# Order of loads, gathers and first reductions in a ternary feed-forward kernel on one core

## The chip, the cores and the metric

The kernel runs on one core of a Trainium2 chip. The metric is the device time of one execution in microseconds (us). Three executions of the kernel before took 71.70, 72.16 and 72.17 us; the median is 72.16 us.

## The reference

The inputs are x (32 x 32 x 256, float32), 32 condition indices, a table of 200 matrices of 32 x 32, three weight matrices of 1024 x 256 values each (w1, w2 and, turned, w3), and three gain vectors g1, g2, g3. Cut to what matters, and with x read as 1024 tokens of 256 features, it computes:

```
xc  = einsum('bct,bcd->bdt', x, cond_w[itok])           # mixes the 32 channels of each batch entry
wq  = round(tanh(w / (mean|w| + 1e-8))) * arctanh(mean|w|)       # for w1, w2, w3
lin(x, w, g) = act_quant(rmsnorm(x, g)) @ wq.T          # act_quant: 127 steps to the row's peak
h   = silu(lin(xc, w1, g1)) * lin(xc, w2, g2)
out = x + lin(h, w3, g3)
```

Each weight matrix needs the mean of its absolute values before any of it can be rounded, so a whole matrix must be in memory, summed and averaged before its tanh starts.

## The kernel before

The 1024 tokens are 8 tiles of 128, handled as 4 pairs. Each engine has one list of work, written out by hand; an engine takes its list strictly in order, and semaphores join the lists.

**SyncE (SP)** issues all bulk loads (`load_w(m, h)` is half h of matrix m, 512 KB; `load_x(p)` is one pair of tiles, 256 KB; `load_g12`, two gain vectors copied to every partition, 128 KB each; `load_g3`, 512 KB). Before the change it waits for nothing until the last of them (lines 190 to 201).

**GpSimd (POOL)** makes constants and issues eight gathers (`gather(t)`, line 242), an indirect DMA each: 128 rows of 32 floats of the condition table for one tile of tokens. Each pair of tiles needs two gathers. `make_ident` makes the identity for the transposes; `minus_one` is an operand of `arctanh`.

**VectorE (DVE)** and **ScalarE (ACT)** each sum the absolute values of one half of w1 and of w2 (`abs_sum_half`, lines 486 and 371); ACT sums both halves of w3. **TensorE (PE)** adds these up over the partitions (`total(m)`, line 737), DVE forms the mean and its inverse (`mean(m)`, lines 502 to 505), and ACT applies tanh with that inverse as its scale and rounds (`tanh(m)`, line 376). PE turns the rounded matrix (`w_turn`, line 767), and ACT and DVE copy it out of PSUM (`keep_w`).

For a pair p of token tiles DVE multiplies the gathered rows into block diagonals (`diagonal(p)`, line 495, waiting for both gathers of the pair), PE multiplies x by them (`condition(p)`, line 747), ACT sums squares (`x_squares(p)`, line 387), DVE applies the gains (`x_gains(p)`, line 539, which waits for both sums of squares of the pair), takes the peak (`x_peak_of(p)`, line 544) and forms the scales (`x_scales(p)`, lines 551 to 556). After that, from `hidden(0)` (line 573) on, the eight tiles go through the two up projections, the gate, the gain, the rounding and the down projection.

Three pieces of the lists matter here beside those in the diff. PE's begins `total(0)`, `condition(0)`, `w_turn(0, 0)`, `condition(1)`, `total(1)`, `total(2)`, `w_turn(0, 1)`, `w_turn(1, 0)`. ACT's goes on, behind `x_squares(0)`, with `keep_w(0, 0)`, `abs_sum_half(2, 0)`, `x_squares(1)`, `abs_sum_half(2, 1)`, `tanh(1)`. DVE's goes on, behind `mean(1)`, with `x_gains(1)`, `x_scales(0)`, `x_peak_of(1)`, `x_scales(1)`, `mean(2)`, `diagonal(2)`. Neither PE's list nor these stretches are changed.

Of the kernel before, what the change touches and what calls it, by code (L numbers as in the profile page):

```python
# [39 lines left out]
def adaln_ffn(nc, x, cond, cond_w, w1, g1, w2, g2, w3, g3, out):  # L40
    ctx = ExitStack()
    with ctx:
# [6 lines left out]
        def sem(name):  # L49
            return ctx.enter_context(nc.semaphore(name))  # L50
# [20 lines left out]
        minus_one = sb("minus_one", [P, 3])  # L71
# [63 lines left out]

        group_made, part_made, ones_made, ident_made = sem("group_made"), sem("part_made"), sem("ones_made"), sem("ident_made")
        blocks_made, roots_made, lift_made = sem("blocks_made"), sem("roots_made"), sem("lift_made")
        cond_cast, chan_made, idx_summed, idx_ready, diag_ready = sem("cond_cast"), sem("chan_made"), sem("idx_summed"), sem("idx_ready"), sem("diag_ready")

        abs_a, abs_v, tot_ready, mean_step, inv_ready, mean_ready = sem("abs_a"), sem("abs_v"), sem("tot_ready"), sem("mean_step"), sem("inv_ready"), sem("mean_ready")  # L140
# [22 lines left out]
        @block.sync  # L163
        def _(sp):
            def load_w(m, h):
                n = w_sb[m].shape[1] // 2
                sp.dma_start(w_sb[m][:, h * n:(h + 1) * n, :], w_rows[m][:, h * n:(h + 1) * n, :]).then_inc(w_in[m][h], 16)

            def load_x(p):
                sp.dma_start(x_sb[:, 2 * p:2 * p + 2, :], x_rows[:, 2 * p:2 * p + 2, :]).then_inc(x_in[p], 16)  # L170

            def turn(t):
                sp.wait_ge(hr_ready, t + 1)
                if t >= TURNED:
                    sp.wait_ge(y_ready, t - TURNED + 1)
                sp.dma_start_transpose(hr_t[:, t % TURNED], hr[:, t % 2]).then_inc(ht_in[t % TURNED], 16)

            def store(t):
                sp.wait_ge(out_ready, t + 1)
                sp.dma_start(out_rows[:, t, :], x_sb[:, t, :]).then_inc(stored, 16)  # L180

            sp.dma_start(cond_i[:], cond.rearrange("(t b) -> b t", b=PER_TILE), allow_slow_non_contiguous=True).then_inc(cond_in, 16)
            def load_g12():
                for k, g in enumerate((g1, g2)):
                    sp.dma_start(g12[:, k, :], g.partition_broadcast(P)).then_inc(g12_in, 16)

            def load_g3():
                sp.dma_start(g3_all[:], g3.partition_broadcast(P)).then_inc(g3_in, 16)

            load_w(0, 0)  # L190
            load_w(0, 1)
            load_w(1, 0)
            load_x(0)
            load_w(1, 1)
            load_g12()
            load_x(1)
            load_w(2, 0)
            load_w(2, 1)
            load_x(2)
            load_x(3)  # L200
            load_g3()
            turn(0)
            turn(1)
            turn(2)
            turn(3)
            store(0)
            store(1)
            turn(4)
            turn(5)
            store(2)  # L210
            store(3)
            store(4)
            store(5)
            store(6)
            store(7)
            sp.wait_ge(stored, 16 * TILES)

        @block.gpsimd
        def _(pool):
# [18 lines left out]
            def gather(t):  # L238

                if t == 0:  # L240
                    pool.wait_ge(idx_ready, 1)
                pool.indirect_dma_start(cw_rows[:, t, :], None, cond_rows,  # L242
                                        bass.IndirectOffsetOnAxis(ap=row_idx[:, t:t + 1].bitcast(UINT32), axis=0)
                                        ).then_inc(cw_in[t // 2], 16)

            def make_ident():
                pool.memset(ident[:], 0.0).then_inc(ident_made, 1)
                pool.wait_ge(ident_made, 1)
                pool.affine_select(out=ident[:], in_=ident[:], compare_op=ALU.not_equal, fill=1.0, base=0,
                                   pattern=[[-1, P]], channel_multiplier=1).then_inc(ident_made, 1)  # L250

            def make_roots():
                pool.memset(roots[:, 0, :], 0.5).then_inc(roots_made, 1)
                pool.memset(roots[:, 1, :], -0.5).then_inc(roots_made, 1)
                pool.memset(minus_one[:], -1.0).then_inc(roots_made, 1)
                pool.memset(halves[:, 0:2], 0.5 * FLOOR_STEP).then_inc(roots_made, 1)
                pool.memset(halves[:, 2:3], 0.5 * FLOOR_STEP / UNIT).then_inc(roots_made, 1)

# [4 lines left out]
            def x_roots(p):  # L263

                if p == 0:
                    pool.wait_ge(roots_made, 5)
                pool.wait_ge(xss_ready, 2 * (p + 1))
                pool.tensor_scalar(x_base[:, p, :], x_ss[:, p, :], FLOOR_STEP ** 2 / FEAT, FLOOR_STEP ** 2 * EPS,
                                   ALU.mult, ALU.add).then_inc(xbase_ready, 1)
                pool.wait_ge(xbase_ready, p + 1)  # L270
                pool.tensor_tensor(x_root[:, p], x_base[:, p, :].unsqueeze(1).to_broadcast([P, 2, 2]), roots[:], ALU.pow).then_inc(xroot_ready, 1)
# [15 lines left out]

            def arctanh():

                pool.wait_ge(roots_made, 5)  # L290
                pool.wait_ge(u_ready, 1)
                pool.tensor_scalar(u_less, u, 1.0, -1.0, ALU.mult, ALU.add).then_inc(lg_step, 1)
                pool.wait_ge(lg_step, 1)
                pool.tensor_tensor(over, y, u_less, ALU.subtract).then_inc(lg_step, 1)
                pool.tensor_tensor(inv_u, u, minus_one[:], ALU.pow).then_inc(lg_step, 1)
                pool.wait_ge(lg_step, 3)
                pool.tensor_tensor(more, over, inv_u, ALU.mult).then_inc(lg_step, 1)
                pool.wait_ge(lg_step, 4)
                pool.wait_ge(log_done, 1)
                pool.tensor_tensor(total, log_u[:], more, ALU.add).then_inc(lg_step, 1)  # L300
                pool.wait_ge(lg_step, 5)
                pool.tensor_tensor(atanh[:], total, halves[:], ALU.mult).then_inc(atanh_ready, 1)
# [21 lines left out]
            make_roots()  # L324
            gather(0)
            gather(1)
            gather(2)
            make_ident()
            gather(3)
            gather(4)  # L330
            gather(5)
            gather(6)
# [32 lines left out]
        def _(act):  # L365
            nc.scalar.preload_act_table_set("silu_and_others")

            def abs_sum_half(m, h):
                n = w_sb[m].shape[1] // 2
                act.wait_ge(w_in[m][h], 16)  # L370
                act.activation(abs_values[:, 2 * m + h].rearrange("p (a b) -> p a b", a=n), w_sb[m][:, h * n:(h + 1) * n, :], ACT.Abs,  # L371
                               accum_out=abs_sum[:, 2 * m + h:2 * m + h + 1]).then_inc(abs_a, 1)

            def tanh(m):
                act.wait_ge(inv_ready, m + 1)
                act.activation(w_int[m][:], w_sb[m][:], ACT.Tanh, scale=inv_mean[:, m:m + 1]).then_inc(w_rounded, 1)  # L376
# [50 lines left out]
                act.activation(hr[:, t % 2], hg[:, t % 2], ACT.Copy, scale=h_scale[:, r:r + 1], bias=LIFT).then_inc(hr_ready, 1)  # L427

            abs_sum_half(0, 0)
            abs_sum_half(1, 0)  # L430
            tanh(0)
            x_squares(0)
            keep_w(0, 0)
            abs_sum_half(2, 0)
# [37 lines left out]
        def _(dve):  # L472
# [9 lines left out]
            def abs_sum_half(m, h):  # L482

                n = w_sb[m].shape[1] // 2
                dve.wait_ge(w_in[m][h], 16)
                dve.tensor_reduce(abs_sum[:, 2 * m + h:2 * m + h + 1], w_sb[m][:, h * n:(h + 1) * n, :], AX.XY, ALU.add,  # L486
                                  apply_absolute_value=True).then_inc(abs_v, 1)

            def diagonal(p):

                t = slice(2 * p, 2 * p + 2)
                if p == 0:
                    dve.wait_ge(blocks_made, 3)
                dve.wait_ge(cw_in[p], 32)
                dve.tensor_tensor(cw_diag[:, t].rearrange("p t (b d) -> p t b d", b=PER_TILE),  # L495
                                  cw_rows[:, t].unsqueeze(2).to_broadcast([P, 2, PER_TILE, CHAN]),
                                  blocks[:].unsqueeze(1).to_broadcast([P, 2, PER_TILE, CHAN]), ALU.mult).then_inc(diag_ready, 1)
# [44 lines left out]
            def x_peak_of(p):  # L542
                dve.wait_ge(xg_ready, 2 * (p + 1))
                dve.tensor_reduce(x_peak[:, p], xg[:, p], AX.X, ALU.max,  # L544
                                  apply_absolute_value=True).then_inc(xpeak_ready, 1)
# [88 lines left out]
                dve.tensor_copy(hr_t[:, t % TURNED], t_ps[t % 2][:, :].bitcast(INT16).rearrange("p (j n) -> p j n", j=KH)).then_inc(hq_ready, 1)  # L634

            abs_sum_half(0, 1)
            diagonal(0)
            mean(0)
            abs_sum_half(1, 1)
            diagonal(1)  # L640
            x_gains(0)
            x_peak_of(0)
            mean(1)
            x_gains(1)
            x_scales(0)
# [268 lines left out]
```

## Time and profile before

| | |
|---|---|
| time, three executions | 71.70, 72.16, 72.17 us, median 72.16 |
| span of the profiled execution, first to last instruction | 68.9 us, 3.3 us under the median time |
| DVE busy | 52.7 us, 76% of the span |
| ACT busy | 47.0 us, 68% |
| POOL busy | 46.5 us, 68% |
| PE busy | 44.3 us, 64% |
| DMA busy | over 90% of 16 engines in most slices from 3.4 to 17.2 us |

Spans and starts below are counted from the first instruction of the profiled execution. What lies outside the span (3.3 us against the median) is part of the time and holds no instruction of the kernel.

### The profile page before, as it was taken

What the parts mean: (1) busy time and instruction counts of PE and PEld (TensorE: products, weight loads), DVE (VectorE), ACT (ScalarE), POOL (GpSimd) and SP (SyncE); (2) the same over time, 40 slices, a digit from 0 to 9 for tenths busy, and PEclk for the clock granted to TensorE, in tenths of its full rate; (3) what the DMA queues carried; (4) which work ended last, traced back from release to release, by engine and by line L of the source; (5) the groups of instructions that cost most, each with busy time, mean ns of one, the idle gap of its engine ahead of it and who ended that gap; (6) DMA issues with size and microseconds to landing.
All of it is one profiled execution on the core that took longest, in us unless ns stands there. A gap on an engine that the chain in (4) does not pass through costs nothing.

```text
span 68.9 us, 978 instructions
## 1 busy us (share of the span) xinstructions
PE 44.3 (64%) x270; PEld 26.8 (39%) x270; DVE 52.7 (76%) x107; ACT 47.0 (68%) x72; POOL 46.5 (68%) x78
## 2 busy tenths in 40 slices
PE   0300230989466999669646967989999520998940
PEld 0200220657356885123514352243635400656620
DVE  0200602739899879999999999999999999998830
ACT  5206150879999999889996798999994897060000
POOL 5677688675276675789988769999698399800000
PEclk9999999999996589999999999999999999559999
DMA  0499999999100000000000007434272096902222
GB/s 0 85 369 363 351 297 326 421 366 342 47 0 0 0 0 0 10 0 5 0 5 0 0 0 152 93 65 97 55 141 88 27 131 120 261 4 76 75 77 76
DMA packets 11705, 7.79 MB, mean 113 GB/s; under 512 B 6836, under 2 KB 11316, under 8 KB 11700
## 3 DMA queue, kind: packets, MB, share of 16 engines
q1 hardware_dynamic: 11444, 7.60, 39.1%
q0 software_dynamic: 256, 0.13, 0.7%
q8 instruction: 2, 0.03, 0.2%
q14 instruction: 3, 0.02, 0.1%
HBM read 5.11 MB, written 1.05 MB: 89 GB/s over the span
## 4 chain that ended last, share of the span: by engine, by line
DVE 31%; PE 19%; DMA 16%; issue 13%; ACT 11%; POOL 4%; DVEq 0%; POOLq 0%
DMA cw_rows<-in_L_cond_weights,row_idx 9%; DVE hid L573 8%; PE y_ps L847 8%; ACT w_int L376 6%; DVE h_peak L582 5%; DMA hr_t<-hr 5%; PE t_ps L767 4%; DVE xg L539 3%; DVE x_peak L544 3%; ACT abs_values L371 3%; DVE w_t L526 3%; PE y_ps L790 2%; DMA cond_i<-in_itok_B 2%; POOL h_root L313 2%; PE y_ps L747 2%
## 5 line engine op out<-in xcount | busy, mean ns | idle before, releaser
L322 POOL TENSOR_TENSOR hg<-hid,g_all 128x1024 f32<-128x1024 f32 x7 | 16.5, 2364 | 2.5 <-ACT hr L427 1.8
L427 ACT ACTIVATE hr<-hg,h_scale 128x1024 int16<-128x1024 f32 x7 | 8.0, 1147 | 4.1 <-DVE h_scale L596 4.1
L573 DVE SCALAR_TENSOR_TENSOR hid<-v_ps,x_deq,gate 128x1024 f32<-128x1024 f32 x8 | 10.2, 1278 | 0.0
L242 POOL DMA_INDIRECT cw_rows<-in_L_cond_weights,row_idx x8 | 7.9, 984 | 3.0 <-issue 2.2
L847 PE MATMUL y_ps<-w_t,hr_t 128*128 128x256 f16 x64 | 9.8, 305 | 0.0
L582 DVE TENSOR_REDUCE h_peak<-hg 128x1 f32<-128x1024 f32 x8 | 9.6, 1204 | 0.0
L798 PE MATMUL a_ps<-w_t,xq_t 128*128 128x512 bf16 x32 | 8.2, 380 | 1.6 <-DVE xq_t L562 0.9
L798 PE MATMUL v_ps<-w_t,xq_t 128*128 128x512 bf16 x32 | 8.3, 381 | 1.1 <-DVE hid L573 0.9
L411 ACT ACTIVATE gate<-a_ps,x_deq 128x1024 f32<-128x1024 f32 x8 | 8.8, 1106 | 0.1
L419 ACT ACTIVATE h_sq_junk<-hid 128x1024 bf16<-128x1024 f32 x8 | 8.4, 1045 | 0.6 <-DVE hid L573 0.6
L376 ACT ACTIVATE w_int<-w_sb,inv_mean 128x2048 int16<-128x2048 f32 x3 | 6.0, 1995 | 2.8 <-DVE inv_mean L504 2.8
L371 ACT ACTIVATE abs_values<-w_sb 128x1024 bf16<-128x1024 f32 x4 | 4.2, 1054 | 5.1 <-DMA w_sb<-in_L_ffn_w 5.1
L847 PEld LDWEIGHTS y_ps<-w_t,hr_t 128*128 128x128 f16 x64 | 6.3, 108 | 2.2 <-issue 0.2
L737 PE MATMUL v_ps<-abs_sum,ones 128*128 128x1 f32 x12 | 2.4, 300 | 6.5 <-DVE abs_sum L486 5.0
L313 POOL TENSOR_TENSOR h_root<-h_base,roots 128x2 f32<-128x2 f32 x8 | 5.6, 697 | 0.7
L747 PE MATMUL a_ps<-x_sb,cw_diag 128*128 128x256 f32 x8 | 4.1, 674 | 2.8 <-DVE cw_diag L495 2.8
L495 DVE TENSOR_TENSOR cw_diag<-cw_rows,blocks 128x256 f32<-128x256 f32 x4 | 1.8, 455 | 4.9 <-DMA cw_rows<-in_L_cond_weights,row_idx 4.9
L767 PE MATMUL t_ps<-ident,w_int 128*128 128x128 f16 x48 | 4.3, 249 | 1.8 <-ACT w_int L376 1.8
L737 PEld LDWEIGHTS v_ps<-abs_sum,ones 128*128 128x128 f32 x12 | 2.5, 277 | 6.8 <-issue 5.1
L798 PEld LDWEIGHTS a_ps<-w_t,xq_t 128*128 128x128 bf16 x32 | 2.8, 97 | 5.9 <-ACT gate L411 3.5
L486 DVE TENSOR_REDUCE abs_sum<-w_sb 128x1 f32<-128x1024 f32 x2 | 2.4, 1214 | 3.4 <-DMA w_sb<-in_L_ffn_w 3.4
L845 PE MATMUL y_ps<-lifted,tiny 1*128 1x256 f16 x8 | 2.3, 290 | 4.1 <-DMA hr_t<-hr 3.0
(87 smaller groups left out, 91.5 us busy)
## 6 DMA issues: line engine op xcount, KB each, us to landing
w_sb<-in_L_ffn_w SPq DMA_DIRECT2D x6, 512.0 KB, 6.7
x_sb<-in_x SPq DMA_DIRECT2D x4, 256.0 KB, 8.7
out<-x_sb SPq DMA_DIRECT2D x8, 128.0 KB, 1.8
g_all<-in_L_ffn_g SPq DMA_DIRECT2D x1, 512.0 KB, 10.4
g<-in_L_ffn_g SPq DMA_DIRECT2D x2, 128.0 KB, 7.4
cw_rows<-in_L_cond_weights,row_idx POOLq DMA_INDIRECT x8, 5.8
hr_t<-hr SPq DMA_TRANSPOSE x6, 3.1
cond_i<-in_itok_B SPq DMA_DIRECT2D x1, 0.1 KB
```

What stands on the lines that cost most here:

```text
L242: pool.indirect_dma_start(cw_rows[:, t, :], None, cond_rows, bass.IndirectOffsetOnAxis(ap=row_idx[:, t:t + 1].bitcast(UINT32), axis=0)).th ...
L313: pool.tensor_tensor(h_root[:, r], h_base[:, r:r + 1].to_broadcast([P, 2]), roots[:, :, 0], ALU.pow).then_inc(hroot_ready, 1)
L322: pool.tensor_tensor(hg[:, t % 2], hid[:, t % 2], g3_all[:], ALU.mult).then_inc(hg_ready, 1)
L376: act.activation(w_int[m][:], w_sb[m][:], ACT.Tanh, scale=inv_mean[:, m:m + 1]).then_inc(w_rounded, 1)
L411: act.activation(gate[:, t % 2], a_ps[:], ACT.Silu, scale=x_deq[:, t // 2, 0, t % 2:t % 2 + 1]).then_inc(gate_ready, 1)
L419: act.activation(h_sq_junk[:, t % 2], hid[:, t % 2], ACT.Square, accum_out=h_ss[:, r:r + 1]).then_inc(hss_ready, 1)
L427: act.activation(hr[:, t % 2], hg[:, t % 2], ACT.Copy, scale=h_scale[:, r:r + 1], bias=LIFT).then_inc(hr_ready, 1)
L573: dve.scalar_tensor_tensor(hid[:, t % 2], v_ps[:], x_deq[:, t // 2, 1, t % 2:t % 2 + 1], gate[:, t % 2], ALU.mult, ALU.mult).then_inc(hid_ ...
L582: dve.tensor_reduce(h_peak[:, r:r + 1], hg[:, t % 2], AX.X, ALU.max, apply_absolute_value=True).then_inc(hpeak_ready, 1)
L767: last = pe.transpose(t_ps[h][:, o:o + P], v.bitcast(FP16), ident[:])
L798: last = pe.matmul(out_ps[:, n * HALF:(n + 1) * HALF], xq_t[:, which, c, t * P:(t + 1) * P], w_t[which][:, c, n * HALF:(n + 1) * HALF], st ...
L847: last = pe.matmul(y, hr_t[:, t % TURNED, j, :].bitcast(FP16), w_t[2][:, j, :], start=False, stop=(j == KH - 1))
```

## The change

SP now issues w1 and the first pair of x, then waits until POOL has issued two gathers, goes on with the gains, w2 and the second pair of x, waits until four gathers are issued, and goes on with the rest. POOL signals with two small memsets, which are the former memset of `minus_one` cut in two; `make_ident` moves behind the fourth gather. ACT's `tanh(0)` moves ahead of `abs_sum_half(1, 0)`. On DVE `mean(0)` moves ahead of `diagonal(0)`, and `x_gains(0)` and `x_peak_of(0)` move ahead of `abs_sum_half(1, 1)` and of `diagonal(1)`.

```diff
@@ SyncE @@
             load_w(0, 0)
             load_w(0, 1)
+            load_x(0)
+            sp.wait_ge(gathers_begun, 1)
+            load_g12()
             load_w(1, 0)
-            load_x(0)
+            load_x(1)
             load_w(1, 1)
-            load_g12()
-            load_x(1)
+            sp.wait_ge(gathers_begun, 2)
             load_w(2, 0)
+            load_x(2)
             load_w(2, 1)
-            load_x(2)
             load_x(3)
             load_g3()
@@ GpSimd @@
-                pool.memset(minus_one[:], -1.0).then_inc(roots_made, 1)
...
-                    pool.wait_ge(roots_made, 5)
+                    pool.wait_ge(roots_made, 4)
...
-                pool.wait_ge(roots_made, 5)
+                pool.wait_ge(roots_made, 4)
+                pool.wait_ge(gathers_begun, 2)
...
             gather(0)
             gather(1)
+            pool.memset(minus_one[:, 0:1], -1.0).then_inc(gathers_begun, 1)
             gather(2)
+            gather(3)
+            pool.memset(minus_one[:, 1:3], -1.0).then_inc(gathers_begun, 1)
             make_ident()
-            gather(3)
             gather(4)
@@ ScalarE @@
             abs_sum_half(0, 0)
+            tanh(0)
             abs_sum_half(1, 0)
-            tanh(0)
             x_squares(0)
@@ VectorE @@
             abs_sum_half(0, 1)
+            mean(0)
             diagonal(0)
-            mean(0)
+            x_gains(0)
             abs_sum_half(1, 1)
+            x_peak_of(0)
             diagonal(1)
-            x_gains(0)
-            x_peak_of(0)
             mean(1)
             x_gains(1)
```

## Rows read from the trace of the kernel before

**Rows 1.** Chain that ended last, 0 to 36 us: start us, us, what.
```profile
5.33 6.12 DMA cw_rows<-in_L_cond_weights,row_idx
17.53 0.76 ACT x_sq_junk L387 x4
19.32 1.90 ACT w_int L376
```

**Rows 2.** Timeline of DVE: start us, us, engine, line, operation, tiles, [idle before <-releaser].
```profile
6.85 1.22 DVE L486 TENSOR_REDUCE abs_sum<-w_sb 128x1 f32<-128x1024 f32 x1 [3.36 <-DMA w_sb<-in_L_ffn_w]
11.55 0.43 DVE L495 TENSOR_TENSOR cw_diag<-cw_rows,blocks 128x256 f32<-128x256 f32 x1 [3.48 <-DMA cw_rows<-in_L_cond_weights,row_idx]
11.89 0.15 DVE L502 TENSOR_SCALAR eps_mean<-v_ps 128x1 f32<-128x1 f32 x1
12.21 1.21 DVE L486 TENSOR_REDUCE abs_sum<-w_sb 128x1 f32<-128x1024 f32 x1
14.85 0.43 DVE L495 TENSOR_TENSOR cw_diag<-cw_rows,blocks 128x256 f32<-128x256 f32 x1 [1.43 <-DMA cw_rows<-in_L_cond_weights,row_idx]
15.20 1.28 DVE L539 TENSOR_TENSOR xg<-a_ps,g 128x512 f32<-128x512 f32 x2
16.51 1.22 DVE L544 TENSOR_REDUCE x_peak<-xg 128x4 f32<-128x1024 f32 x1
18.03 0.16 DVE L502 TENSOR_SCALAR eps_mean<-v_ps 128x1 f32<-128x1 f32 x1 [0.30 <-PE v_ps L737]
```

**Rows 3.** Timeline of ACT, same columns.
```profile
12.27 2.00 ACT L376 ACTIVATE w_int<-w_sb,inv_mean 128x2048 int16<-128x2048 f32 x1 [2.77 <-DVE inv_mean L504]
14.18 0.36 ACT L387 ACTIVATE x_sq_junk<-a_ps 128x256 bf16<-128x256 f32 x1
18.18 1.05 ACT L371 ACTIVATE abs_values<-w_sb 128x1024 bf16<-128x1024 f32 x1
19.21 2.00 ACT L376 ACTIVATE w_int<-w_sb,inv_mean 128x2048 int16<-128x2048 f32 x1
```

**Rows 4.** Timeline of PE, same columns.
```profile
8.21 0.98 PE L737 MATMUL v_ps<-abs_sum,ones 128*128 128x1 f32 x4 [5.01 <-DVE abs_sum L486]
12.03 2.07 PE L747 MATMUL a_ps<-x_sb,cw_diag 128*128 128x256 f32 x4 [2.83 <-DVE cw_diag L495]
15.33 2.08 PE L747 MATMUL a_ps<-x_sb,cw_diag 128*128 128x256 f32 x4
17.20 0.79 PE L737 MATMUL v_ps<-abs_sum,ones 128*128 128x1 f32 x4
```

**Rows 5.** Timeline of POOL, same columns: second gather, fourth gather.
```profile
5.33 0.95 POOL L242 DMA_INDIRECT cw_rows<-in_L_cond_weights,row_idx x1 [0.30 <-issue]
8.57 0.96 POOL L242 DMA_INDIRECT cw_rows<-in_L_cond_weights,row_idx x1 [0.38 <-issue]
```

**Rows 6.** Gathers, issue start to landing: the second alone, then all eight.
```profile
DMA to landing us min/median/max: 6.1/6.1/6.1
...
DMA to landing us min/median/max: 5.1/5.8/6.4
```

**Rows 7.** Timeline of SP, same columns: the two gain loads of load_g12.
```profile
3.86 1.41 SPq L185 DMA_DIRECT2D g<-in_L_ffn_g x2
```

**Rows 8.** Six weight loads, issue start to landing: all; then the last, issued at 6.3.
```profile
DMA to landing us min/median/max: 4.1/6.7/9.4
...
w_sb<-in_L_ffn_w SPq DMA_DIRECT2D x1, 512.0 KB, 9.4
```

**Rows 9.** Instructions of line 747: duration ns min/median/max, first and last start us, form.
```profile
L747 PE MATMUL a_ps<-x_sb,cw_diag x8: 634/634/795, 12.0 to 16.8; 128*128 128x256 f32 x8
L747 PE MATMUL y_ps<-x_sb,cw_diag x8: 379/379/743, 24.0 to 26.4; 128*128 128x256 f32 x8
```

**Rows 10.** Stretches: length, busy PE, PEld, DVE, ACT, POOL (instructions), PEclk, DMA, GB/s.
```profile
3.40:7.50 4.10, 0.00 (x0) 0.00 (x0) 0.74 (x2) 1.15 (x2) 3.10 (x3) 1.00 1.07 361
18.00:21.20 3.20, 1.04 (x12) 0.90 (x12) 3.07 (x10) 3.20 (x6) 2.14 (x4) 1.00 0.00 1
22.00:23.00 1.00, 1.00 (x12) 0.89 (x11) 0.90 (x5) 0.98 (x4) 0.70 (x2) 0.50 0.00 0
15.50:29.00 13.50, 10.77 (x68) 8.14 (x68) 12.21 (x31) 13.44 (x27) 8.29 (x19) 0.87 0.15 51
29.50:53.00 23.50, 19.30 (x122) 9.35 (x121) 23.27 (x38) 21.60 (x28) 20.84 (x23) 1.00 0.25 51
```

More of the change, by code:

```diff
@@ L137, in adaln_ffn @@
         blocks_made, roots_made, lift_made = sem("blocks_made"), sem("roots_made"), sem("lift_made")
+        gathers_begun = sem("gathers_begun")
         cond_cast, chan_made, idx_summed, idx_ready, diag_ready = sem("cond_cast"), sem("chan_made"), sem("idx_summed"), sem("idx_ready"), sem("diag_ready")
```

## The prediction

> **What bounds the kernel now.** I read the chain of waits first, then the timelines of the engines around its early links, then what each DMA took to land, and last the busy times of long stretches. The chain shows a gather on the path for 6.12 us (5.33 to 11.46), and later tanh of w2 from 19.32 [rows 1]. DVE shows why: `diagonal(0)` starts at 11.55 after 3.48 us idle for its gathers, and `mean(0)` stands behind it at 11.89 [rows 2], although PE had the total of w1 at 8.21 + 0.98 = 9.19 [rows 4]. ACT idles 2.77 us for that mean and starts tanh of w1 at 12.27 [rows 3]. The second wait for gathers ends with `diagonal(1)` at 14.85 [rows 2]. From there one chain runs: `condition(1)` at 15.33 for 2.08 us [rows 4], `x_squares(1)` 0.76 us [rows 1], the last sum of w3 at 18.18 and tanh of w2 at 19.21 [rows 3]. Behind it there is no slack: ACT is busy 13.44 of the 13.5 us to 29.0, and DVE 23.27 of 23.5 us from 29.5 to 53 [rows 10]. So a shift of `diagonal(1)` and tanh of w2 is a shift of the end. The question is when `diagonal(1)` starts.
>
> **mean(0) and tanh(0) earlier.** On DVE `mean(0)` now follows the sum of w1's half (6.85 to 8.07) and waits only for the total at 9.19. From total to mean I take the gap of the second mean, 17.20 + 0.79 = 17.99 to 18.03, 0.04 us [rows 2, 4]; from mean to tanh 12.27 - 11.89 = 0.38 [rows 2, 3]. Tanh of w1 starts at 9.61, 2.66 us earlier. ACT's next instruction starts 14.18 - 12.27 = 1.91 later [rows 3], at 11.52. The load of w1 is first in the queue before and after, so this does not move.
>
> **The sum of w2's first half behind tanh.** It costs 19.21 - 18.18 = 1.03 us [rows 3] and ends at 12.55, then `x_squares(0)` 0.76 us [rows 1] plus 0.05 to release DVE: 13.36. Before, this sum lay under ACT's idle time ahead of tanh; now it stands between tanh and `x_squares(0)`.
>
> **x_gains(0) and x_peak_of(0) ahead of diagonal(1).** This is the step that I price highest. `x_gains(0)` waits for `x_squares(0)`, so DVE stands still from about 10 to 13.36, and then does three pieces ahead of `diagonal(1)`: gains 16.51 - 15.20 = 1.31, sum 1.21, peak 1.22 [rows 2], together 3.74. `diagonal(1)` starts at 17.10 instead of 14.85: **+2.25 us**. Whether gathers three and four come early no longer matters: the fourth moves from 8.57 [rows 5] to about 7.9, and lands by 7.9 + 6.4 = 14.3 even with the slowest landing [rows 6], 2.8 us before DVE asks. Before, gains and peak (2.5 us) were hidden in DVE's wait for `condition(1)` and the total of w2, which ended at 18.03 [rows 2]; that wait is now empty, since PE takes `condition(1)` ahead of the total. ACT then idles for `x_squares(1)`.
>
> **The loads.** The second gather's instruction ends at 5.33 + 0.95 = 6.28 [rows 5], the signal follows at about 6.4. SP then spends 1.41 us on the two gain loads [rows 7], so w2's first half is issued at about 7.85 instead of 2.3. What it takes to land lies between the fastest weight load, 4.1, and the slowest, 9.4 [rows 8]; it is nearest to the first, since the queue has nearly drained (1.25 MB at 361 GB/s [rows 10] is 3.5 us of traffic). That gives 11.95, and ACT asks at 11.52: +0.4, or nothing if it lands 0.4 us faster. The second half of w2 (about 14) is asked for by DVE at 14.7: hidden by that stall. W3's first half is asked for after `keep_w(0, 0)`, at 14.3 or later; its last half after `x_squares(1)` at about 20. From the signal to that half 2.75 MB flow, 7.6 us at 361 GB/s, so it lands near 17: hidden by the 2.25 us step, and late next if that step were absent. The second wait of SP costs nothing: the signal comes at 8.9, SP gets there at 9.3.
>
> **The first two gathers.** Bulk ahead of them shrinks, but they are issued at the same times. The second landed 6.1 us after its start [rows 6]; the fastest of all took 5.1, at the end of the traffic. By these it lands between 5.33 + 5.1 = 10.4 and 11.4; below nothing shown. `condition(0)` follows `diagonal(0)` by 12.03 - 11.55 = 0.48 and takes 2.07 [rows 2, 4], so `x_squares(0)` could start at 13.0 to 14.0, against 12.55 from ACT's own list: +0.4 to +1.45. This and the late w2 overlap, they do not add; with both at their near ends +0.4, with both better 0. I take +0.2.
>
> The first two gathers show 6.1 us, with DMA full at 361 GB/s [rows 6, 10]. The Trainium skill, page "DMA: Bandwidth & Descriptors", section "Anatomy of one DMA — SWDGE (gpsimd) path", gives such a DMA a fixed cost of about 2.0 us; by that, as an estimate, the second would be there by 8.3, and the sum would be +2.25 without the 0.2.
>
> **Small edits.** One memset is cut in two, each about 0.1 us in POOL's list; the moved `make_ident` is wanted by PE's transposes only after 12 us and is ready by 9.5. `arctanh`'s new wait was met 14 us before. All at nothing, hidden by gathers five to eight, which are asked for after 21 us.
>
> **The sum.** +2.25 + 0.2 = +2.45 us on a span of 68.9, thus 71.35. The time holds 3.3 us beside the span, at the median of 72.16; the forecast is **74.6 us**.
>
> **Rival A: the gathers land as late as before.** Then `diagonal(0)` waits to 11.4, the loads are held back for nothing, `x_squares(0)` starts at 14.0, and `diagonal(1)` moves by 2.25 + 1.45 = 3.7: 75.9 us. For it: the gather issued last, when traffic was thin, still took 5.1 us [rows 6]. Against: the bulk that stood in front is gone by about 7.5. Beside it stands a rule of the Trainium skill, page "DMA: Bandwidth & Descriptors", section "Queues, rings and completion order": an engine takes turns between its queues packet by packet. By that rule bulk in another queue hardly holds a gather up, and emptying it gains little. Chance 0.2.
>
> **Rival B: TensorE at its upper clock in condition(1).** The same four matmuls take 634 ns each at 12 to 17 us and 379 later [rows 9], and after PE was busy 1.04 of 3.2 us the granted clock fell to 0.50 (1.2 GHz), up from 1.00 (2.4 GHz) before [rows 10]. In the new order PE idles about 4 us ahead of `condition(1)`, which speaks for the slow figure. If it ran at 379, 4 x 0.255 = 1.0 us comes off: +1.45, 73.6 us. Chance 0.15.
>
> **Rival C: faster, since weights and not diagonal(1) release tanh of w2.** Decides if `diagonal(1)` starts by about 14, that is, if DVE does not stand before `x_gains(0)`. Then w3's last half at about 17.1 is the gate: its sum 1.03, tanh at 18.2 instead of 19.21, -1.0: 71.2 us. For it: gathers are indeed the wait in the chain [rows 1], and tanh of w1 gains 2.66 us. Against: DVE takes its list in order, and `x_gains(0)` needs tanh, a sum and the squares of ACT first. Chance 0.06.
>
> **Rival D: nothing to tell.** The 2.45 us would have to come back from the some 3 us that ACT idles ahead of `x_squares(1)`, or behind 29 us, where DVE has 0.23 us idle in the following 23.5 [rows 10]. About 72.2 us. Chance 0.06.
>
> **How the numbers follow.** The forecast has 0.53. Its own range is 74.1 to 75.1 (0 to 0.4 for loads and gathers, 0.3 for what the clock does to PE behind it). The range to A's far side and down to B's is 73.2 to 76.2; it leaves out C, D and the tails. Changes under 1% (0.7 us) can't be told from none, as the three runs spread over 0.5 us. Slower: the forecast, A and B, 0.88; faster: C, 0.06; the same: D, 0.06.
>
> **What would show it.** On DVE: `mean(0)` at 9.2, an idle stretch ended by ACT's squares ahead of `x_gains(0)` at 13.4 to 13.8, `diagonal(1)` at 17.1 to 17.6 without a wait for its gathers. On ACT: tanh of w1 at 9.6, an idle stretch of some 3 us before `x_squares(1)`, tanh of w2 at 21.4 to 21.7. If `diagonal(0)` starts past 11, it is A; if the matmuls of `condition(1)` show 379 ns, B; if `diagonal(1)` is late and the end is not, the shift was not carried, and my reading of the slack is wrong.

## The result, and the profile after

The kernel after takes 75.69 us in the median of four runs (75.17 to 76.26), against 72.16 us before: 3.5 us slower by the medians. Executions of one kernel fall into a faster and a slower state; every ratio below compares the faster ones alone, so it can differ from that of the medians by over 1%. The ratio is 1.053 here, with a 95% interval of 1.044 to 1.061. The forecast was 74.6 us, 2.45 us slower. The direction and the wide range (73.2 to 76.2) held. The forecast's own range, 74.1 to 75.1, did not: the size was about 1.1 us short. On another chip, in the run `after_again` below, the same two kernels lay 4.5 us apart by the medians.

Each of the four executions of the kernel after takes 1.8 us more than its span (75.97 us for the profiled one, with a span of 74.2). If the same holds for the profiled execution of before, that one took about 70.7 us and was a quick one, 1.5 us under its median. That is why the two traces differ by 5.3 us and the medians by 3.5. The "3.3 us beside the span" of the sections above was thus a wrong reading. It also flattered the forecast: by its own sum the span was to be 71.35 us, and it is 74.2, 2.85 us more; that the time came within 1.1 us is in part luck.

The chain that ended last in the kernel after, in its first part (start us, us, what), answers to [rows 1]:

```profile
7.34 6.04 DMA w_sb<-in_L_ffn_w
13.40 1.15 ACT abs_values L376 x2
14.55 0.74 ACT x_sq_junk L392 x4
15.31 1.29 DVE xg L544 x2
16.60 1.13 DVE abs_sum L491
17.73 1.13 DVE x_peak L549
18.86 0.34 DVE cw_diag L500
```

Before, the chain ran through a gather. Now it runs through the load of w2's first half, ACT's sum and squares, and then the three pieces that stand ahead of `diagonal(1)` in DVE's list. The gains, the sum and the peak of the last rows are the forecast's step of 3.74 us, in the forecast's order; from the start of the first to the start of `diagonal(1)` they take 3.46 us in the timeline below.

The same engines in their timelines. First DVE, which answers to [rows 2]:

```profile
9.07 0.16 DVE L507 TENSOR_SCALAR eps_mean<-v_ps 128x1 f32<-128x1 f32 x1 [1.17 <-PE v_ps L742]
9.40 0.42 DVE L500 TENSOR_TENSOR cw_diag<-cw_rows,blocks 128x256 f32<-128x256 f32 x1
15.31 1.29 DVE L544 TENSOR_TENSOR xg<-a_ps,g 128x512 f32<-128x512 f32 x2 [5.49 <-ACT x_sq_junk L392]
16.52 1.21 DVE L491 TENSOR_REDUCE abs_sum<-w_sb 128x1 f32<-128x1024 f32 x1
17.64 1.21 DVE L549 TENSOR_REDUCE x_peak<-xg 128x4 f32<-128x1024 f32 x1
18.77 0.42 DVE L500 TENSOR_TENSOR cw_diag<-cw_rows,blocks 128x256 f32<-128x256 f32 x1
```

Then ACT, which answers to [rows 3]:

```profile
9.47 2.00 ACT L381 ACTIVATE w_int<-w_sb,inv_mean 128x2048 int16<-128x2048 f32 x1 [3.15 <-DVE inv_mean L509]
13.40 1.06 ACT L376 ACTIVATE abs_values<-w_sb 128x1024 bf16<-128x1024 f32 x1 [1.94 <-DMA w_sb<-in_L_ffn_w]
21.36 0.39 ACT L392 ACTIVATE x_sq_junk<-a_ps 128x256 bf16<-128x256 f32 x1 [3.02 <-PE a_ps L752]
23.12 2.00 ACT L381 ACTIVATE w_int<-w_sb,inv_mean 128x2048 int16<-128x2048 f32 x1
```

`diagonal(0)` no longer waits for its gathers. DVE stands idle 5.49 us ahead of `x_gains(0)`, `diagonal(1)` starts at 18.77 (before 14.85, +3.92), and tanh of w2 at 23.12 (before 19.21, +3.91). Where the 1.67 us against the forecast's 17.10 come from is in the second row of ACT: it asks for w2 at 11.46 and gets it at 13.40.

From issue to landing, for the second gather and for w2's first half, which answers to [rows 6, 8]:

```profile
DMA to landing us min/median/max: 2.3/2.3/2.3
...
w_sb<-in_L_ffn_w SPq DMA_DIRECT2D x1, 512.0 KB, 6.0
```

### The profile page after: what moved, and what is told of

Read it like the earlier page. It is cut to its first block, busy times and chain, and to the rows that moved or that the text cites. A ratio compares the mean times of both kernels' runs of the same rounds, so it can differ in the third digit from the quotient of the medians.

```text
span 74.2 us, 976 instructions
## 1 busy us (share of the span) xinstructions
PE 45.3 (61%) x267; PEld 28.1 (38%) x270; DVE 52.8 (71%) x107; ACT 47.1 (63%) x72; POOL 46.6 (63%) x79
## 4 chain that ended last, share of the span: by engine, by line
DVE 34%; PE 22%; DMA 16%; issue 12%; POOL 6%; ACT 5%; SPq 1%; DVEq 0%; POOLq 0%
DMA w_sb<-in_L_ffn_w 8%; DVE hid L578 7%; PE y_ps L852 7%; DMA hr_t<-hr 5%; DVE xg L544 5%; DVE h_peak L587 5%; DVE x_peak L549 4%; PE t_ps L772 3%; ACT abs_values L376 3%; POOL cw_rows L245 3%; PE a_ps L752 3%; PE y_ps L752 3%; DVE w_t L531 3%; PE y_ps L795 2%; ACT x_sq_junk L392 2%
## 5 line engine op out<-in xcount | busy, mean ns | idle before, releaser
L544 DVE TENSOR_TENSOR xg<-a_ps,g 128x512 f32<-128x512 f32 x4 | 2.6, 684 | 5.5 <-ACT x_sq_junk L392 5.5
L270 POOL TENSOR_SCALAR x_base<-x_ss 128x2 f32<-128x2 f32 x4 | 0.8, 192 | 7.5 <-ACT x_sq_junk L392 7.5
L742 PEld LDWEIGHTS v_ps<-abs_sum,ones 128*128 128x128 f32 x12 | 3.0, 326 | 6.5 <-issue 4.9
L752 PEld LDWEIGHTS a_ps<-x_sb,cw_diag 128*128 128x128 f32 x8 | 2.4, 326 | 8.0 <-DVE cw_diag L500 7.6
L772 PE MATMUL t_ps<-ident,w_int 128*128 128x128 f16 x48 | 4.8, 266 | 0.7 <-ACT w_int L381 0.7
```

The source lines that it names most:

```text
L752: last = pe.matmul(xc_ps[p][:, i, :], cw_diag[:, 2 * p + i, :], x_sb[:, 2 * p + i, :], start=True, stop=True)
L772: last = pe.transpose(t_ps[h][:, o:o + P], v.bitcast(FP16), ident[:])
```

## The experiments

Times of one table row come from the same chip. The medians are over all runs. Where there is no ratio, none was formed. "diag(1)" and "tanh(w2)" are starts in each profile, in us.

| kernel | time us | before, same chip | ratio (95% interval) | diag(1) | tanh(w2) |
|---|---|---|---|---|---|
| after | 75.69 | 72.16 | 1.053 (1.044 to 1.061) | 18.77 | 23.12 |
| only_lists | 74.95 | 71.19 | 1.058 (1.048 to 1.067) | 18.57 | 22.92 |
| only_loads | 73.81 | 71.19 | 1.041 (1.028 to 1.053) | 16.90 | 21.40 |
| gains_second | 75.02 | 71.19 | 1.047 (1.032 to 1.062) | 17.10 | 21.45 |
| diag_first | 73.79 | 71.19 | 1.031 (1.013 to 1.049) | 16.76 | 21.11 |
| after_again | 75.72 | 71.23 | 1.077 (1.066 to 1.088) | 18.66 | 23.01 |
| no_gate | 76.93 | 71.23 | 1.093 (1.080 to 1.106) | 19.86 | 24.21 |
| row_gains | 74.08 | 71.23 | | 16.94 | 21.28 |
| gains_early | 71.79 | 71.23 | | 14.11 | 18.47 |
| mean_tanh | 71.28 | 71.53 | 0.999 (0.993 to 1.005) | 14.91 | 19.01 |
| two_gates | 69.94 | 71.53 | 0.979 (0.972 to 0.985) | 11.45 | 17.50 |

**The two halves of the change, alone.** `only_lists` is the kernel before with this:

```diff
 ScalarE:  abs_sum_half(0, 0)
+          tanh(0)
           abs_sum_half(1, 0)
-          tanh(0)
 VectorE:  abs_sum_half(0, 1)
+          mean(0)
           diagonal(0)
-          mean(0)
+          x_gains(0)
           abs_sum_half(1, 1)
+          x_peak_of(0)
           diagonal(1)
-          x_gains(0)
-          x_peak_of(0)
```

> The loads and gathers of the kernel before, with the three moves in the lists of VectorE and ScalarE. Theory 1 (the order on VectorE and the late first half of w2 both make it slow): the first two gathers land at 11.4 us as before, condition(0) ends at 14.1, x_gains(0) starts at about 15.0, the sum of w2 and the peak follow, diagonal(1) starts at 18.6 to 18.8, about 3.8 us later than before, and the time is 3.5 to 4 us over the kernel before. Theory 2 (only the loads make it slow): within 1 us of before.

Measured: 74.95 against 71.19 us, +3.8 us. DVE in this kernel:

```profile
11.65 0.42 DVE L495 TENSOR_TENSOR cw_diag<-cw_rows,blocks 128x256 f32<-128x256 f32 x1 [2.19 <-DMA cw_rows<-in_L_cond_weights,row_idx]
18.57 0.41 DVE L495 TENSOR_TENSOR cw_diag<-cw_rows,blocks 128x256 f32<-128x256 f32 x1
```

Both rows are where Theory 1 put them. With late gathers the list order costs 3.72 us at `diagonal(1)`, more than the 2.25 of the forecast, since the squares cannot start before `diagonal(0)` at 11.65.

`only_loads` is the kernel after with those list moves undone.

> The loads, gathers and signals of the kernel after, with the lists of VectorE and ScalarE as before. Theory 1: the first gathers land at 7.7 us, but w2's first half lands at 13.4 and ScalarE's list has it ahead of tanh of w1, which starts at 14.5 instead of 9.5; tanh of w2 at 21 to 21.5, 2 us later than before, time 1.5 to 2.5 us over before. Theory 2 (only the loads make it slow): 3.5 us over before, as much as the whole change.

Measured: 73.81 us, +2.6 us, slightly over Theory 1's 1.5 to 2.5. So each half by itself makes the kernel slower, and they overlap: 3.8 + 2.6 = 6.4, while both together cost 3.5 us on one chip and 4.5 on another, by the medians. With the old lists the loads hurt because ACT's old list has the late w2 ahead of tanh of w1:

```profile
13.45 1.06 ACT L376 ACTIVATE abs_values<-w_sb 128x1024 bf16<-128x1024 f32 x1 [6.91 <-DMA w_sb<-in_L_ffn_w]
14.50 1.99 ACT L381 ACTIVATE w_int<-w_sb,inv_mean 128x2048 int16<-128x2048 f32 x1
```

**Which list move costs.** `mean_tanh` keeps `mean(0)` and `tanh(0)` early on the kernel before, and leaves gains and peak behind `diagonal(1)`.

```diff
 VectorE:  abs_sum_half(0, 1)
+          mean(0)
           diagonal(0)
-          mean(0)
           abs_sum_half(1, 1)
           diagonal(1)
           x_gains(0)
           x_peak_of(0)
```

> The kernel before with only mean(0) ahead of diagonal(0) and tanh(0) ahead of the first sum of w2; the gains and the peak stay behind diagonal(1), loads and gathers are those of before. Theory 1 (of the list moves only the gains and the peak ahead of diagonal(1) cost): tanh of w1 at 9.6 instead of 12.3, but the squares wait for diagonal(0), whose gathers land at 11.5, so they start at 14.1 as before, diagonal(1) at 14.9, within 0.4 us of before; the 3.8 us of only_lists are all from the gains and the peak. Rival (the sum of w2 behind tanh costs too): diagonal(1) past 15.5 or time over 0.8 us above before.

Measured: no change that can be told, ratio 0.999. Tanh of w1 starts at 9.63, 2.6 us earlier, and nothing comes of it, because the squares wait for `diagonal(0)`, at 11.86 behind its gathers. The 3.8 us of `only_lists` are thus the gains and the peak ahead of `diagonal(1)`.

`diag_first` is the kernel after with that one move undone.

```diff
           diagonal(0)
-          x_gains(0)
           abs_sum_half(1, 1)
-          x_peak_of(0)
           diagonal(1)
+          x_gains(0)
+          x_peak_of(0)
```

> The kernel after with VectorE's x_gains(0) and x_peak_of(0) put back behind the second sum of w2 and diagonal(1). Theory 1: the second sum of w2 now waits for its load (15.7 us) and diagonal(1) starts at 16.9 instead of 18.8, so 1.5 to 2 us under the kernel after, still 1.5 to 2 us over before. Rival (diagonal(1) is not what the end hangs on): no change against the kernel after.

Measured: 73.79 us, 2.6 us over before by the medians and 3.1% by the ratio, more than the 1.5 to 2 us of Theory 1; after costs 5.3% to 7.7%. The comparison with after is across chips, so the profile says it best: `diagonal(1)` at 16.76, 2.0 us earlier, as Theory 1 said, now behind the load of w2's second half:

```profile
15.63 1.22 DVE L491 TENSOR_REDUCE abs_sum<-w_sb 128x1 f32<-128x1024 f32 x1 [5.67 <-DMA w_sb<-in_L_ffn_w]
16.76 0.41 DVE L500 TENSOR_TENSOR cw_diag<-cw_rows,blocks 128x256 f32<-128x256 f32 x1
```

What is left is the loads.

**Why w2 lands late.** The kernel after moves 48, 139, 139 and 225 GB/s in the four microseconds from 7 on, where before moved 352, 346, 321 and 210. In that stretch the two gain loads run. Length of the stretch, then as in [rows 10]:

```profile
8.00:9.00 1.00, 0.94 (x4) 0.93 (x4) 0.00 (x0) 0.00 (x0) 1.00 (x3) 1.00 0.48 139
9.00:10.00 1.00, 0.16 (x2) 0.13 (x1) 0.71 (x4) 0.53 (x1) 0.47 (x3) 1.00 0.55 139
10.00:11.00 1.00, 1.00 (x3) 0.82 (x4) 0.00 (x0) 1.00 (x1) 0.86 (x1) 1.00 0.81 225
```

`gains_second` swaps two lines of SyncE in the kernel after:

```diff
-            load_g12()
             load_w(1, 0)
+            load_g12()
```

> The kernel after with one swap in SyncE's list: the two gain loads go behind the first half of w2. Theory 1 (the two loads that copy one row to all partitions run slowly and hold up w2 behind them): w2's first half lands at 10 to 11 us instead of 13.4, the squares start at 12.6, diagonal(1) at 17.1 to 17.5 instead of 18.8, unless the gains now land past 13.4; time 1.2 to 1.8 us under the kernel after. Rival (a queue that has drained is slow to start again, whatever is loaded): w2's first half still lands at 12.5 or later and the time falls by under 0.7 us.

The profile is Theory 1's: w2's first half takes 3.7 us to land instead of 6.0, is there at 10.1, and ACT no longer waits for it. `diagonal(1)` starts at 17.10, the figure of the forecast's sum without its loads term. That the two agree to the digit is chance, as a wait of 0.31 us for w2's second half, not in the sum, stands among the three pieces:

```profile
w_sb<-in_L_ffn_w SPq DMA_DIRECT2D x1, 512.0 KB, 3.7
```

```profile
13.24 1.29 DVE L544 TENSOR_TENSOR xg<-a_ps,g 128x512 f32<-128x512 f32 x2 [3.44 <-ACT x_sq_junk L392]
14.84 1.22 DVE L491 TENSOR_REDUCE abs_sum<-w_sb 128x1 f32<-128x1024 f32 x1 [0.31 <-DMA w_sb<-in_L_ffn_w]
17.10 0.42 DVE L500 TENSOR_TENSOR cw_diag<-cw_rows,blocks 128x256 f32<-128x256 f32 x1
```

The time did not settle it: 75.02 us, with runs from 74.05 to 75.65 us, and a ratio whose interval overlaps the one of after. That is less than the 1.2 to 1.8 us that Theory 1 had promised.

`row_gains` tests what about the gain loads is slow. Its gains are rows of w1 and w2, so they are not the right values.

```diff
-                sp.dma_start(g12[:, k, :], g.partition_broadcast(P))
+                sp.dma_start(g12[:, k, :], (w1, w2)[k][0:P, :])
```

> The kernel after with the two gain loads reading 128 different rows of w1 and of w2 instead of one row 128 times, same bytes and packets; the gains are thus not the right ones. Theory 1 (reading one row for all partitions is what is slow): both land by about 9.5 instead of 11.6, w2's first half at 10.7 to 11.2 instead of 13.4, diagonal(1) at 17.1 to 17.3, time 1.3 to 2 us under after. Rival (the queue is slow after it has drained, or the gathers three and four slow it): w2's first half still at 12.5 or later.

Measured: 74.08 us against 75.72 us of `after_again` on the same chip, -1.6 us, and no run of the one reaches into the other's (72.90 to 74.29, 75.39 to 75.96). The same 256 KB in the same place of the queue, read from 128 different rows each, and w2 lands in 4.1 us instead of about 6.0:

```profile
w_sb<-in_L_ffn_w SPq DMA_DIRECT2D x1, 512.0 KB, 4.1
```

```profile
16.94 0.41 DVE L500 TENSOR_TENSOR cw_diag<-cw_rows,blocks 128x256 f32<-128x256 f32 x1
```

So the 1.9 us that w2 lands sooner are the price of reading one row 128 times, and not of a queue that had drained. A part of the low rate is there without it: `row_gains` moves 199 and 201 GB/s in the two microseconds from 8 on, and 376 in the next, where after moves 225. Its DVE needs 16.94 - 13.48 = 3.46 us for gains, sum and peak, as in after, with no wait among them. `after_again` is the unchanged kernel after, beside the others of this chip:

> The kernel after, unchanged, as the measure for the others on the same chip. w2's first half lands at 13.2 to 13.5 us, diagonal(1) at 18.5 to 18.9, 3.5 to 4.2 us over before.

It took 75.72 us, with `diagonal(1)` at 18.66. It stood 4.5 us over the median of before on this chip, more than I had put down; by the ratio, 7.7%, it is more than twice the forecast's 2.45 us (3.4% of 72.16).

**What the waits of SyncE are worth.** `no_gate` is the kernel after without them:

```diff
-            sp.wait_ge(gathers_begun, 1)
...
-            sp.wait_ge(gathers_begun, 2)
```

> The kernel after without SyncE's two waits for the gathers; the order of the loads is that of after. Theory 1 (held-back bulk is what brings the gathers early, and costs w2 its place): the first two gathers land at 11 to 11.5 us again, w2's first half at about 10.5, the squares start at 14.1 because diagonal(0) is late, diagonal(1) at 18.3 to 18.8: as slow as after. Rival (queues take turns packet by packet, so bulk does not hold gathers up): the gathers land at 7.7 as in after, w2 at 9 to 10, diagonal(1) at 17.1, time 1.3 to 2 us under after.

Measured: 76.93 us, 1.2 us over `after_again`; the slowest run of that one, 75.96, is under the quickest here, 76.43. The second gather took longer than I expected of Theory 1, 7.5 us where it takes 2.3 behind SyncE's wait:

```profile
DMA to landing us min/median/max: 7.5/7.5/7.5
```

```profile
12.95 0.42 DVE L498 TENSOR_TENSOR cw_diag<-cw_rows,blocks 128x256 f32<-128x256 f32 x1 [2.85 <-DMA cw_rows<-in_L_cond_weights,row_idx]
19.86 0.41 DVE L498 TENSOR_TENSOR cw_diag<-cw_rows,blocks 128x256 f32<-128x256 f32 x1
```

The rival is out. The waits are the one part of the change that does its work, and they save 1.2 us as the other parts stand. About 0.5 us of the delay is there at ACT's first sum of w1, at 5.80 against 5.31 in `after_again`. By then the kernels do differ: here the gain loads are issued at 2.77. But in `gains_early` and `two_gates`, which issue them as early, that sum starts at 5.65 and 5.42, so how much of it belongs to the edit stays open.

**A version under both.** `gains_early` puts the slow gain loads in the pause ahead of the first wait, drops the second wait, and has DVE's list as in `diag_first`.

```diff
             load_x(0)
+            load_g12()
             sp.wait_ge(gathers_begun, 1)
-            load_g12()
             load_w(1, 0)
+            load_w(1, 1)
             load_x(1)
-            load_w(1, 1)
-            sp.wait_ge(gathers_begun, 2)
             load_w(2, 0)
-            load_x(2)
             load_w(2, 1)
+            load_x(2)
```

> Attempt at a version under both kernels: as after, but the gains are loaded ahead of the one wait of SyncE that is kept, w2's two halves follow it at once, and VectorE takes the second sum of w2 and diagonal(1) ahead of x_gains(0). If the gains' load fills the pause: the first gathers by 9.5, w2's halves at 10.5 and 12, diagonal(1) at 13.2 to 14, tanh of w2 no earlier than its last w3 half allows (about 17.5 to 18.5), time 0.5 to 1.5 us under before. If the gains' load holds the gathers up as the weights did: the first gathers at 10.5 or later, and the time within 1 us of before.

Measured: 71.79 us, with before at 71.23: no gain. The front worked only in part: the first gathers are there by 9.0, but the fourth takes 6.2 us again, and DVE gets it at 14.11. `hidden(0)` starts 0.75 us earlier than before. The trace shows those 0.75 us given back behind it, as told below.

`two_gates` gives gathers three and four an emptier queue too, and puts `diagonal(1)` right behind `diagonal(0)`. Against `gains_early`:

```diff
             load_g12()
             sp.wait_ge(gathers_begun, 1)
             load_w(1, 0)
-            load_w(1, 1)
             load_x(1)
+            sp.wait_ge(gathers_begun, 2)
+            load_w(1, 1)
             load_w(2, 0)
...
             diagonal(0)
+            diagonal(1)
             abs_sum_half(1, 1)
-            diagonal(1)
             x_gains(0)
             x_peak_of(0)
```

> Attempt under both kernels: w1, the first x and the gains, then the first wait; w2's first half and the second x, then the second wait; then the rest, w3 ahead of the later x. VectorE: mean(0), both diagonals, the second sum of w2, then gains and peak. Theory 1 (bulk ahead of a gather sets when it lands): gathers three and four land at 10.5 to 11.5 instead of 14.1 in gains_early, w2's second half at about 12.3, condition(1) right behind the turns of w1 at 13, tanh of w2 at 17.2 to 17.6, 1.5 us ahead of before, time 1 to 1.8 us under before. Rival (a later clock drop of TensorE in the tail eats it, as in gains_early): hidden(0) 1.5 us ahead of before but the time within 0.7 us of it.

Measured: 69.94 us, ratio 0.979: 1.6 us under before by the medians, and the quickest of all. It changes several things at once, and what each is worth was not measured. DVE, then ACT:

```profile
11.45 0.43 DVE L500 TENSOR_TENSOR cw_diag<-cw_rows,blocks 128x256 f32<-128x256 f32 x1 [1.39 <-DMA cw_rows<-in_L_cond_weights,row_idx]
13.42 1.22 DVE L491 TENSOR_REDUCE abs_sum<-w_sb 128x1 f32<-128x1024 f32 x1 [1.54 <-DMA w_sb<-in_L_ffn_w]
```

```profile
11.62 1.04 ACT L376 ACTIVATE abs_values<-w_sb 128x1024 bf16<-128x1024 f32 x1
12.66 0.36 ACT L392 ACTIVATE x_sq_junk<-a_ps 128x256 bf16<-128x256 f32 x1
17.50 1.99 ACT L381 ACTIVATE w_int<-w_sb,inv_mean 128x2048 int16<-128x2048 f32 x1
```

The fourth gather takes 3.6 us instead of 6.2; ACT goes from tanh of w1 through sum and squares without a stop. W2's second half lands at 13.4, a microsecond later than I expected, behind the pause of the second wait, and is covered by ACT's work.

## Why the prediction was right, and where it fell short

**mean(0) and tanh(0) earlier:** right. 9.07 and 9.47 against 9.23 and 9.61.

**x_gains(0) and x_peak_of(0) ahead of diagonal(1), +2.25 us:** right, and near in size. `gains_second` and `row_gains`, in which w2's first half is in time, have `diagonal(1)` at 17.10 and 16.94 against 17.10 worked out; `mean_tanh` beside `only_lists` shows that this move and no other of the lists costs. The three pieces were put at 3.74 us and take 3.46. I had added up their lengths, but each piece starts about 0.1 us before the one ahead of it ends.

**The loads and the first two gathers, +0.2 us together:** this is the step that failed. It was mis-sized and stood on the wrong rows. The gathers were priced at 5.1 to 6.1 us, and the second took 2.3; they cost nothing. W2 was priced at the 4.1 us of the fastest weight load, +0.4 at the most. It was issued at 7.34, 0.5 us sooner than forecast, and took 6.0: ACT waited 1.94 us for it. `x_gains(0)` starts at 15.31 instead of 13.36, +1.95 us, and with the 0.28 us of the pieces off, `diagonal(1)` is 18.77 - 17.10 = 1.67 us later than worked out. I looked at how full the queue was and took the gain loads for 256 KB like any other. [Rows 7] gave only what issuing them costs. Before, one microsecond at 10 to 11 us moved 210 GB/s amid 321 and 388, and the gain loads landed soon after it, 7.4 us from their issue; that was a hint:

```profile
9.00:10.00 1.00, 0.20 (x1) 0.11 (x1) 0.00 (x0) 0.50 (x2) 0.69 (x2) 1.00 1.12 321
10.00:11.00 1.00, 0.00 (x0) 0.00 (x0) 0.00 (x0) 0.00 (x0) 0.78 (x1) 1.00 0.91 210
```

**Rival A, late gathers:** its condition did not hold. The Trainium skill, page "DMA: Bandwidth & Descriptors", section "Anatomy of one DMA — SWDGE (gpsimd) path", puts the fixed cost near 2.0 us, and with the queue nearly empty the 2.3 us here agree. The second rule, that an engine takes turns between its queues packet by packet (the same page of the Trainium skill, section "Queues, rings and completion order"), did not carry over to time: 7.5 us in `no_gate` against 2.3 in after is a hold-up by bulk in another queue. By what means the bulk does this was not tried. Rival A's size, 75.9 us, is near the result, but by another way: through w2, not through the gathers. The stated range held the result because it reached out to this rival, so that is luck too.

**Rival B, the upper clock in condition(1):** did not occur. The four matmuls of `condition(1)` took 2.09 us, the slow figure, as in [rows 9]:

```profile
L752 PE MATMUL a_ps<-x_sb,cw_diag x8: 634/634/796, 9.9 to 20.7; 128*128 128x256 f32 x8
```

In `mean_tanh` they did take 1.13 us, 0.95 less, and tanh of w2 started only 0.2 us sooner than before: ACT, busy with its own list, took up the squares at 17.26, though `condition(1)` had ended at 16.52. In the kernel before, `condition(1)` ends at 17.41 and ACT is free at 17.44, so the one chain of the forecast is two that end together, and an earlier `diagonal(1)` does not carry over whole: in `two_gates` it starts 3.40 us sooner than before, and tanh of w2 1.71.

**Rival C and D:** `diagonal(1)` did not start early, and the shift was carried.

**A shift of diagonal(1) is a shift of the end:** right in the main. In the traces the difference between after and before is 3.92 at `diagonal(1)`, 3.91 at tanh of w2, 4.58 at `hidden(0)`, 4.85 from `hidden(3)` to `hidden(7)` without a change, and 5.29 at the last three residuals. In the long stretch DVE has no slack, 23.36 of 23.6 us, as in the last of [rows 10]:

```profile
34.00:57.60 23.60, 18.75 (x118) 9.23 (x119) 23.36 (x39) 21.61 (x28) 20.64 (x22) 1.00 0.25 51
```

I had allowed 0.3 us for what the clock does behind. Of the 1.38 us of growth, most is not the change's, as a second trace of the same kernel shows.

The first growth, 0.67 us, lies where TensorE runs at 1.2 GHz in after, having stood idle 6.44 us ahead of `condition(1)`. Before, the granted clock was back at 1.00 from 25 us on:

```profile
16.20:29.80 13.60, 9.12 (x49) 7.62 (x50) 9.94 (x28) 9.28 (x16) 5.95 (x15) 0.50 0.27 99
```

The four matmuls of `condition(2)` show it, in after and then in `after_again`:

```profile
27.95 2.05 PE L752 MATMUL y_ps<-x_sb,cw_diag 128*128 128x256 f32 x4
27.83 1.10 PE L752 MATMUL y_ps<-x_sb,cw_diag 128*128 128x256 f32 x4 [0.19 <-DVE xq_t L567]
```

From tanh of w2 to `hidden(0)` after takes 10.88 us, `after_again` 10.21, and before 10.21. As far as two traces tell, these 0.67 us belong to the execution and not to the change.

The next growth, 0.27 us, does belong to the change or to something that comes with its loads and signals: from `hidden(1)` to `hidden(2)` all nine profiles with them take 4.80 to 4.82 us, and the three without 4.54 or 4.55. Why was not tried. It is in one DVE instruction, first before, then after:

```profile
34.84 0.82 DVE L551 SCALAR_TENSOR_TENSOR x_step<-x_peak,x_root 128x4 f32<-128x4 f32 x1
39.42 1.09 DVE L556 SCALAR_TENSOR_TENSOR x_step<-x_peak,x_root 128x4 f32<-128x4 f32 x1
```

The last growth, 0.44 us, is one wait near the end, DVE for PE's turn of tile 6. The lines of who waited for whom, in before, after and `after_again`:

```profile
DVE hr_t L634 <- PE t_ps L830: 0.2, 1, 0.2
DVE hr_t L639 <- PE t_ps L835: 0.7, 1, 0.7
DVE hr_t L639 <- PE t_ps L835: 1.5, 1, 1.5
```

The same kernel shows 0.7 and 1.5 us, so the 0.44 us can't be laid to the change either. The same holds for `two_gates` and `gains_early`, whose difference to before grows by 0.9 and 1.4 us from `hidden(0)` to the end of their profiled executions. `gains_early` lost its 0.75 us there; whether it must is not shown. `two_gates` led by 1.39 at `hidden(0)` and by 0.49 at the end, and its median still led by 1.6.

## What to carry to other kernels

In a list that is taken in order, a piece that waits long for another engine must stand behind all that could be done without it: here 3.5 us of gains, sum and peak ahead of a block diagonal whose data was there cost more than the wait that was removed. What a long stretch behind the change adds or gives back should be read from two traces of the same kernel before it is laid to the change. Holding bulk loads back for small gathers works, but the pause must be filled, and the first load behind it should be the one that the path asks for, not a slow one that nobody needs yet. A load that copies one row to all partitions should be priced by the GB/s of the stretch in which it runs, not by its bytes.

## What the runs showed of the hardware

- A gather of 128 rows of 128 bytes landed 2.3 us after its issue with the bulk queue nearly empty (the second of after), and 5.1 to 7.5 us after it with bulk loads under way (before and `no_gate`).
- While two loads that copy 1 KB to 128 partitions ran, the rate was 139 to 225 GB/s for three microseconds; with 128 different rows as the source it was 199 to 376, and w2 behind them landed 1.9 us sooner.
- The tail of one and the same kernel differs by 0.8 us between two profiled executions: from the fourth-last residual to the third-last, after takes 2.43 us and `after_again` 3.22. TensorE's granted clock averaged 0.79 from 61 to 69 us in the first and 0.57 in the second. In both TensorE had stood idle 3.5 us before its work there, waiting for a transpose by DMA. What sets the place of the low stretch was not tried.

```profile
61.00:69.00 8.00, 4.88 (x34) 3.19 (x34) 7.29 (x15) 3.09 (x5) 3.89 (x5) 0.79 0.62 115
61.00:69.00 8.00, 5.72 (x34) 3.82 (x34) 6.50 (x14) 2.30 (x5) 3.09 (x5) 0.57 0.40 99
```
- In before the granted clock is printed as 1.00 from 12 to 17 us, where a matmul of `condition(0)` or `condition(1)` takes 634 ns, and also past 25 us, where the same form takes 379. A stretch that reads 1.00 early in a trace is to be checked by the length of its matmuls.
